# A ring of eight Wq slices, loads of Wq paced by x, and x tiles loaded as two column halves from two queues

**Profiler page.** One profiled execution on the slowest core, in us unless ns is written; L12 is line 12 of the kernel. 1 busy time (PEld: TensorE's weight loads), 2 busy tenths in 40 slices (PEclk: granted clock), 3 DMA queues, 4 the chain that ended last, 5 costly groups with the idle time before them and its releaser, 6 DMA issues.

```text
span 864.0 us, 11026 instructions; the slowest of 8 cores (860.4 to 864.0 us)
## 1 busy us (share of the span) xinstructions
PE 811.1 (94%) x4034; PEld 384.9 (45%) x4115; DVE 420.3 (49%) x495; ACT 234.7 (27%) x296; POOL 38.6 (4%) x73
## 2 busy tenths in 40 slices
PE   0489999999999999999999999999998999999997
PEld 0244544454444444444444444444443444444443
DVE  3551353021591366445574537462847877444443
ACT  3482545122211121111211111211143444480000
POOL 1001100000100000000000000000010000300000
PEclk9999999999999999999999999999999999999999
DMA  8858997060330651813716436002048452999541
GB/s 207 236 99 175 236 234 136 1 97 1 53 58 1 94 154 58 173 72 87 163 67 132 112 110 110 1 7 91 2 123 202 163 195 97 172 249 232 186 162 74
DMA packets 26068, 104.13 MB, mean 121 GB/s; under 512 B 2464, under 2 KB 6688, under 8 KB 19872
## 3 DMA queue, kind: packets, MB, share of 16 engines
q0 software_dynamic: 13056, 33.56, 25.5%
q1 hardware_dynamic: 12960, 69.86, 24.4%
HBM read 128.57 MB, written 8.39 MB: 159 GB/s over the span
## 4 chain that ended last, share of the span: by engine, by line
PE 87%; DMA 4%; DVE 3%; ACT 3%; issue 2%; another core or an unknown queue 0%; DVEq 0%; ACTq 0%; SPq 0%; POOLq 0%
PE pm L762 25%; PE pm L781 25%; PE pm L872 13%; PE pm L697 9%; PE pm L793 9%; PE kvp L733 2%; DMA xf<-x 2%; ACT xn L347 1%; PE kvp L793 1%; PE pt L680 1%; DMA WQ<-wq 1%; DMA m_cst<-consts 1%; DVE m_bst L464 1%; PE pt L718 1%; DVE m_dd L492 1%
## 5 line engine op out<-in xcount | busy, mean ns | idle before, releaser
L781 PE MATMUL pm<-WV,XT 128*128 128x512 bf16 x1000 | 228.2, 379 | 1.3
L762 PE MATMUL pm<-WK,XT 128*128 128x512 bf16 x1004 | 222.4, 379 | 1.1
L762 PEld LDWEIGHTS pm<-WK,XT 128*128 128x128 bf16 x1024 | 100.0, 98 | 119.9
L781 PEld LDWEIGHTS pm<-WV,XT 128*128 128x128 bf16 x1024 | 98.3, 98 | 110.5
L697 PE MATMUL pm<-XT,WQ 128*128 128x512 bf16 x498 | 113.4, 383 | 4.5 <-DVE XT L478 3.2
L492 DVE RECIPROCAL m_dd<-m_dd 128x512 f32<-128x512 f32 x32 | 107.3, 3352 | 3.3
L414 ACT ACTIVATE KS<-m_Kt,m_decf 128x512 bf16<-128x512 f32 x64 | 46.0, 721 | 194.9 <-DVE m_Kt L587 194.9
L872 PE MATMUL pm<-QO,XT 128*128 128x512 bf16 x438 | 96.5, 379 | 0.5
L587 DVE TENSOR_TENSOR m_Kt<-pm,m_bkB 128x512 f32<-128x512 f32 x64 | 43.8, 688 | 100.4 <-PE pm L762 99.7
L421 ACT CAST m_Vx<-pm 128x512 bf16<-128x512 f32 x64 | 37.7, 589 | 189.2 <-PE pm L781 185.8
L697 PEld LDWEIGHTS pm<-XT,WQ 128*128 128x128 bf16 x512 | 49.9, 99 | 62.8 <-issue 6.8
(11 more groups left out here) (89 smaller groups left out, 479.1 us busy)
## 6 DMA issues: line engine op xcount, KB each, us to landing
xf<-x SPq DMA_DIRECT2D x16, 1024.0 KB, 11.2
WM<-ws SPq DMA_DIRECT2D x16, 1024.0 KB, 5.7
WS<-ws SPq DMA_DIRECT2D x16, 1024.0 KB, 5.0
WQ<-wq POOLq DMA_DIRECT2D x16, 512.0 KB, 16.2
WK<-wk POOLq DMA_DIRECT2D x16, 512.0 KB, 16.5
WV<-wv POOLq DMA_DIRECT2D x16, 512.0 KB, 13.0
xres<-xT SPq DMA_DIRECT2D x16, 512.0 KB, 10.2
yT<-outF SPq DMA_DIRECT2D x16, 512.0 KB, 3.3
```

What stands on the lines that cost most here:

```text
L762: m = E.matmul(out=pm[u % 4][:, :], lhsT=XT[:, kc * SEQ + tc * 128:kc * SEQ + (tc + 1) * 128], rhs=WK[:, kc * 512:(kc + 1) * 512], start=( ...
L781: m = E.matmul(out=pm[u % 4][:, :], lhsT=XT[:, kc * SEQ + tc * 128:kc * SEQ + (tc + 1) * 128], rhs=WV[:, kc * 512:(kc + 1) * 512], start=( ...
```

**Timings so far.**

- time, median of 3 runs: 865.82 us (865.42 to 866.42)
- the profiled execution: 865.51 us, its span 864.0 us (slowest of 8 cores, 860.4 to 864.0)
- TensorE (PE) busy: 811.1 us, 94%
- VectorE (DVE) busy: 420.3 us, 49%
- ScalarE (ACT) busy: 234.7 us, 27%
- chain that ended last: PE 87%, DMA 4%, DVE 3%, ACT 3%, issue 2%
- x load, issue to landing: 11.2 us (median of 16)
- Wq load, issue to landing: 16.2 us (median of 16)

**Computes.**

```python
xn = layernorm(x)                              # x: (4, 2048, 2048) float32
Q = relu(xn @ Wq.T + bq) * decay               # 16 heads of 128
K = relu(xn @ Wk.T + bk) * decay
V = xn @ Wv.T + bv
KV = einsum('bhnd,bhne->bhde', K, V);  Ksum = K.sum(axis=2)
Z = 1 / (einsum('bhnd,bhd->bhn', Q, Ksum) + 1e-6)
s = (einsum('bhnd,bhde->bhne', Q, KV) * Z) @ Wo.T + bo
xn2 = layernorm(xn) * ln_weight + ln_bias
g = silu((xn2 @ sign(weight).T) * max(abs(weight)) * gamma + beta)
return x + s * g
```

**Patch.** The ring of Wq grows from four slices to eight, the ring of x tiles from three to four (the fourth lies in the region `SG`). An own x tile is loaded as two halves of 1,024 columns: the left one by SyncE, the right one by ScalarE, with a semaphore of its own. Wq slices 0 to 6 are asked for only when the x tile with the next number has its left half landed. Six query units instead of four stand before the wait for all eight own tiles, with the transposes of tiles 4 to 7 after units 1, 2, 4 and 5, and the evictions on ScalarE and VectorE are reordered to match. ScalarE's table for the square root is loaded by a dummy operation ahead of the first tile, and the exponential of the positions moves behind the eighth tile. Loads of later tiles, of Wk and of Wv are tied to other query units.

```diff
-NXF = 3
+NXF = 4
+NWQ = 8
+NQ0 = 6
 def q_unit(u):
-    if u < 8:
-        return u % 4, u // 4
-    return 4 + (u - 8) // 2, u % 2
+    if u < 2 * NQ0:
+        return u % NQ0, u // NQ0
+    return u // 2, u % 2
 def q_units_to(dq):
-    return 5 + dq if dq < 4 else 2 * dq + 2
+    return NQ0 + 1 + dq if dq < NQ0 else 2 * dq + 2
...
 # SyncE
 def load_x(i):
-    E.dma_start(out=xf[i % NXF][:, :], in_=ap["x"][i * 128:(i + 1) * 128, :]
+    E.dma_start(out=xf[i % NXF][:, 0:1024], in_=ap["x"][i * 128:(i + 1) * 128, 0:1024]
                 ).then_inc(sem[f"x{i % NXF}_in"], 16)
+    if i >= 8:
+        E.dma_start(out=xf[i % NXF][:, 1024:2048], in_=ap["x"][i * 128:(i + 1) * 128, 1024:2048]
+                    ).then_inc(sem[f"xb{i % NXF}_in"], 16)
...
 for i in range(8, TT):
-    E.wait_ge(sem["q_mm"], 5 + 2 * (i - 8))
+    E.wait_ge(sem["q_mm"], 6 + 2 * (i - 8))
...
 # GpSimd
-for dq in range(4):
-    load_q(dq)
...
-for dq in range(4, KC):
-    E.wait_ge(sem["q_mm"], q_units_to(dq - 4))
+for dq in range(NWQ):
+    if dq < 7:
+        E.wait_ge(sem[f"x{(dq + 1) % NXF}_in"], 16 * ((dq + 1) // NXF + 1))
+    load_q(dq)
+for dq in range(NWQ, KC):
+    E.wait_ge(sem["q_mm"], q_units_to(dq - NWQ))
     load_q(dq)
...
-    if 8 <= dq < 12:
-        load_k(0, dq - 8)
-E.wait_ge(sem["q_mm"], NU)
+    if dq >= 12:
+        load_k(0, dq - 12)
+E.wait_ge(sem["q_mm"], q_units_to(11))
 for j in range(4):
     load_v(0, j)
...
 # ScalarE
-E.wait_ge(sem["c_in"], 16)
-E.activation(out=decf[:, :], in_=cst[:, C_POS:C_POS + TT], func=AF.Exp, ...)
-normalise(0)
+def load_xb(i):
+    if i >= NXF:
+        E.wait_ge(sem["xnd"], i - NXF + 1)
+    E.dma_start(out=xf[i % NXF][:, 1024:2048], in_=ap["x"][i * 128:(i + 1) * 128, 1024:2048]
+                ).then_inc(sem[f"xb{i % NXF}_in"], 16)
+for i in range(NXF):
+    load_xb(i)
+E.wait_ge(sem["cst"], 1)
+E.sqrt(out=warm[:, :], in_=epsc[:, :])
+normalise(0)
 for i in range(1, 4):
     normalise(i)
+    load_xb(i + 3)
     trans_out(i - 1)
+load_xb(7)
 trans_out(3)
-for u in range(4):
-    normalise(4 + u)
-    q_out(u)
-    trans_out(4 + u)
+normalise(4); q_out(0); normalise(5); q_out(1); trans_out(4); normalise(6); q_out(2)
+trans_out(5); q_out(3); normalise(7); q_out(4); trans_out(6); q_out(5); trans_out(7)
+E.wait_ge(sem["c_in"], 16)
+E.activation(out=decf[:, :], in_=cst[:, C_POS:C_POS + TT], func=AF.Exp, ...)
...
 # VectorE
 for j in range(4):
+    if j == 2:
+        E.wait_ge(sem[f"xb{i % NXF}_in"], 16 * (i // NXF + 1))
     E.bn_stats(...)
...
-stats(4); scales(4)
-for i in range(5, 8):
-    stats(i); scales(i); trans_out(i - 1)
-trans_out(7)
+for i in range(4, 7):
+    stats(i); scales(i)
+trans_out(4); stats(7); trans_out(5); scales(7); trans_out(6); trans_out(7)
...
 # TensorE
-for u in range(4):
+for u in range(6):
     q(u)
-    transposes(4 + u)
+    if u in (1, 2, 4, 5):
+        transposes({1: 4, 2: 5, 4: 6, 5: 7}[u])
 E.wait_ge(sem["tea"], 8)
 E.wait_ge(sem["tev"], 8)
-for u in range(4, NU):
+for u in range(6, NU):
     q(u)
-    if u >= 11 and u % 2 and u < 27:
-        transposes(8 + (u - 11) // 2)
+    if u >= 13 and u % 2 and u < 29:
+        transposes(8 + (u - 13) // 2)
```

More of the change, by code:

```diff
@@ L30 @@
     ["c_in", "pos_in", "bk_in", "bv_in", "wk_in", "wv_in"]
-    + [f"x{i}_in" for i in range(NXF)] + [f"wq{i}_in" for i in range(4)]
+    + [f"x{i}_in" for i in range(NXF)] + [f"xb{i}_in" for i in range(NXF)] + [f"wq{i}_in" for i in range(NWQ)]
     + [f"ws{i}_in" for i in range(2)] + [f"wo{i}_in" for i in range(KC)]
@@ L73, in build_program @@
         QO = at("QO", (128, KC * TOWN), BF16, QO_O)
-        xf = [at(f"xf{i}", (128, D), F32, R1_O + 8192 * i) for i in range(NXF)]
-        xn = [at(f"xn{i}", (128, D), BF16, R1_O + 8192 * NXF + 4096 * i) for i in range(2)]
+        xf = [at(f"xf{i}", (128, D), F32, R1_O + 8192 * i if i < 3 else SG_O) for i in range(NXF)]
+        xn = [at(f"xn{i}", (128, D), BF16, R1_O + 24576 + 4096 * i) for i in range(2)]
         x2T = at("x2T", (128, KC * TOWN), BF16, R1_O)
@@ L81, in build_program @@
         WV = at("WV", (128, KC * 512), BF16, R3_O)
-        WQ = [at(f"WQ{i}", (128, D), BF16, R3_O + 4096 * i) for i in range(4)]
+        WQ = [at(f"WQ{i}", (128, D), BF16, R3_O + 4096 * i) for i in range(NWQ)]
         KS = at("KS", (128, TT * 512), BF16, R3_O + 16384)
@@ L99, in build_program @@
             ("sd", (128, TT), F32, 64), ("rstd", (128, TT), F32, 64), ("nmr", (128, TT), F32, 64),
-            ("r12", (128, 8), F32, 32), ("epsc", (128, 1), F32, 32), ("ks", (128, 4), F32, 32),
+            ("r12", (128, 8), F32, 32), ("epsc", (128, 1), F32, 32), ("warm", (128, 1), F32, 32), ("ks", (128, 4), F32, 32),
             ("maxg", (128, KC + 1), F32, 96), ("s11r", (1, 130), F32, 544), ("s11c", (128, 1), F32, 32),
@@ L110, in build_program @@
         cst, idb, decf, mv, sd, rstd, nmr = (misc[k] for k in ("cst", "idb", "decf", "mv", "sd", "rstd", "nmr"))
-        r12, epsc, ks, maxg, s11r, s11c, gsc, ones = (
-            misc[k] for k in ("r12", "epsc", "ks", "maxg", "s11r", "s11c", "gsc", "ones"))
+        r12, epsc, warm, ks, maxg, s11r, s11c, gsc, ones = (
+            misc[k] for k in ("r12", "epsc", "warm", "ks", "maxg", "s11r", "s11c", "gsc", "ones"))
         idf = cst[:, C_ID:C_ID + 128]
@@ L217, in load_x @@
             def load_x(i):
-                E.dma_start(out=xf[i % NXF][:, :], in_=ap["x"][i * 128:(i + 1) * 128, :]
+                E.dma_start(out=xf[i % NXF][:, 0:1024], in_=ap["x"][i * 128:(i + 1) * 128, 0:1024]
                             ).then_inc(sem[f"x{i % NXF}_in"], 16)
+                if i >= 8:
+                    E.dma_start(out=xf[i % NXF][:, 1024:2048], in_=ap["x"][i * 128:(i + 1) * 128, 1024:2048]
+                                ).then_inc(sem[f"xb{i % NXF}_in"], 16)
             load_x(0)
             E.dma_start(out=cst[:, :], in_=ap["consts"][:, :]).then_inc(sem["c_in"], 16)
-            load_x(1)
-            load_x(2)
-            for i in range(3, 8):
+            for i in range(1, NXF):
+                load_x(i)
+            for i in range(NXF, 8):
                 E.wait_ge(sem["xnd"], i - NXF + 1)
@@ L278, in load_q @@
             def load_q(dq):
-                E.dma_start(out=WQ[dq % 4][:, :], in_=ap["wq"][dq * 128:(dq + 1) * 128, :]
-                            ).then_inc(sem[f"wq{dq % 4}_in"], 16)
+                E.dma_start(out=WQ[dq % NWQ][:, :], in_=ap["wq"][dq * 128:(dq + 1) * 128, :]
+                            ).then_inc(sem[f"wq{dq % NWQ}_in"], 16)
             def load_k(dt, j):
@@ L298, in pool_prog @@
                          1.0).then_inc(sem["cst"], 1)
-            for dq in range(4, KC):
-                E.wait_ge(sem["q_mm"], q_units_to(dq - 4))
+            for dq in range(NWQ):
+                if dq < 7:
+                    E.wait_ge(sem[f"x{(dq + 1) % NXF}_in"], 16 * ((dq + 1) // NXF + 1))
                 load_q(dq)
-                if dq == 4:
+            for dq in range(NWQ, KC):
+                E.wait_ge(sem["q_mm"], q_units_to(dq - NWQ))
+                load_q(dq)
+                if dq == NWQ:
                     E.wait_ge(sem["exp"], 2)
@@ L381, in c21 @@
                 E.copy(out=gRaw[:, n * 512:(n + 1) * 512], in_=pm[b % 2][:, :]).then_inc(sem["c21"], 1)
+            def load_xb(i):
[8 more added lines that the diff above has]
+            normalise(0)
+            for i in range(1, 4):
+                normalise(i)
+                load_xb(i + 3)
+                trans_out(i - 1)
+            load_xb(7)
+            trans_out(3)
+            normalise(4)
+            q_out(0)
+            normalise(5)
+            q_out(1)
+            trans_out(4)
+            normalise(6)
+            q_out(2)
+            trans_out(5)
+            q_out(3)
+            normalise(7)
+            q_out(4)
+            trans_out(6)
+            q_out(5)
+            trans_out(7)
             E.wait_ge(sem["c_in"], 16)
@@ L385, in act_prog @@
                          scale=-1.0 / SEQ).then_inc(sem["exp"], 1)
-            normalise(0)
[L387 to L390, removed]
-            for u in range(4):
-                normalise(4 + u)
-                q_out(u)
-                trans_out(4 + u)
             E.wait_ge(sem["pos_in"], 16)
             E.activation(out=epsd[:, :], in_=epsd[:, :], func=AF.Exp, scale=1.0 / SEQ).then_inc(sem["exp"], 1)
-            for u in range(4, 10):
+            for u in range(6, 12):
                 q_out(u)
-            for s in range(5, KC):
-                if s <= 12:
-                    normalise(s + 3)
+            for s in range(6, KC):
+                if s <= 13:
+                    normalise(s + 2)
                 q_out(2 * s)
                 q_out(2 * s + 1)
-                if s <= 12:
-                    trans_out(s + 3)
+                if s <= 13:
+                    trans_out(s + 2)
             E.wait_ge(sem["r12"], 2)
@@ L560, in vec_prog @@
             trans_out(3)
-            stats(4)
-            scales(4)
```

(12 more changed lines are left out.)

**Estimate beforehand.** TensorE bounds the kernel (busy 94% of the span) except at the start, where it waits for normalised tiles; 8 us from an earlier first product and 1 us around the transposes give 865.8 - 9 = 857 us, range 853 to 861.5.

**Effect.** Change in run time: +0.22%.

The changed kernel takes 867.93 us (median of 20 runs) against 866.16 for the kernel before (20 runs); the ratio is 1.0022, with a 95% interval of 1.0014 to 1.0031. The forecast was 857.0 us.

The account below looks back on a forecast made before the run.

Parts of the forecast that it names:

- the forecast's sum: From the start to the end: first product 8 us earlier, 1 us gained around the transposes, 865.8 - 9 = 857 us.
- a gain there reaches the end: Behind the start: TensorE has hardly a wait, so the start's gain carries through, 865.8 - 9 = 857 us.
- The start: Up to the first query product: x goes first, fourth tile's statistics at about 21 us, product at 32 instead of 39.9.
- 46 us of DMA time, enough before about 55 us: Up to the seventh query product: eight x tiles and six Wq slices fit in time, without much slack.
- The rival in the prediction: Before the seventh product: Wq gets a third, 10 us a slice, product at 76 instead of 70, about 872 us; slower 0.05.

**Why the prediction was wrong.**

**Main cause.** The stretch between the first query product and the seventh is bounded by transfers of x tiles and Wq slices. The change loads x as column halves from two queues, and with them the transfers were slower between 30 and 40 us (200 to 216 GB/s against 242 to 248 with whole tiles); it also puts other loads beside the last Wq slices. With whole x tiles from one queue and the broadcasts of positions and biases moved behind the last x tile, all else as changed, the kernel took 856.58 us, 1.2% less than the kernel before; the change as it stands took 867.93. With the broadcasts alone moved it took 862.34, with whole tiles alone 861.06. The 856.58 us is what the forecast's sum gives (857.0), and its first product came at 31.1 to 32.6 us (forecast: 32), so the rest of the sum held.

**Where TensorE works, the forecast held.** It said that TensorE is hardly ever idle behind the start, so that a gain there reaches the end. Between the seventh product and the keys the trace shows nothing longer than 0.33 us of waiting on the slowest core (it was 0.6 before), and the core whose keys start first (164.1 us, before 169.8) also ends first, at 857.1 (before 862.8).

**The start came out smaller, by known terms.** The forecast put the first statistics at 6.7 us, the fourth tile's at 21, and the first product at 32. They came at 8.21, 24.01 and 34.57. The first tile was not early at all (8.00 before). With whole tiles and late broadcasts, where no Wq slice is asked for before the second tile has landed, its statistics start at 6.4 to 8.2 us over the cores (6.3 to 8.0 before), so it wasn't the Wq slices beside it that held it. With whole tiles the first product starts at 31.2 to 32.4 us: the halves cost 2 us already here. Pacing itself works: with all eight Wq slices asked for at the start, the first product came at 39.9 us or later and the kernel took 872.37.

**The step that failed: "46 us of DMA time, enough before about 55 us".** The forecast summed the transfers up to the seventh product, eight x tiles and six Wq slices, and two terms of this sum were mis-sized. The sixth slice landed at 62.1 us (mean over the cores); with the broadcasts moved at 55.3, with whole tiles at 55.9, with both at 49.9.

- *The price of x and Wq rows was that of whole rows from one queue.* With the halves on a second queue the sixteen engines were as full, but moved 200 to 216 GB/s between 30 and 40 us where whole tiles moved 242 to 248: on the slowest core 190 packets of either half of x and 188 of Wq in 10 us, against 229 of whole rows and 228. The right half of the eighth tile reached VectorE at 56.6 us on the slowest core, where the eighth tile's statistics could start at 45.1 with whole tiles. The Trainium skill, page "DMA: Bandwidth & Descriptors", section "Rules for kernel authors", says that spreading DMAs over several engines' queues doesn't help bandwidth. The trace agrees: from 25 to 40 us the slowest core moved 3.43 MB so, and the same core 3.77 MB with whole tiles (278 against 260 GB/s up to 30 us, 204 against 247 from there).
- *The broadcasts were left out.* Three loads, 1 MB written in all, were issued behind the eighth x tile. Before, they ran from about 52 to 59 us on the profiled core, with no other load beside them. The change moves their issue from 46 to 31 us and puts the last Wq slices beside them. While they ran, Wq sent 113 packets in 5 us on the slowest core; with them moved away it sent 213 on the same core. So the sixth slice let TensorE go only at 64.6 us on the slowest core, where the sum had it before about 55. The Trainium skill, page "DMA: Bandwidth & Descriptors", section "Queues, rings and completion order", says that each DMA engine takes turns between its queues, packet by packet. The trace agrees where three queues sent 188, 190 and 190 packets in 10 us, and Wq and the broadcasts 113 and 110 in 5.

**A late load costs twice: the wait, and a slower product behind it.** On the slowest core TensorE sat idle for 3.04 us until 51.05 and for 2.25 until 64.63, and the next product of 16 matmuls took 5.30 us each time instead of 3.62. The mean granted clock in that core's slices from 50 to 55 and from 65 to 70 us was 0.66, so a part of each was at the lower level (1.2 GHz) and not at full speed (2.4 GHz):

```profile
50.00:55.00 5.00, 3.95 (x17) 1.79 (x18) 2.00 (x5) 3.57 (x3) 0.15 (x1) 0.66 0.91 138
...
65.00:70.00 5.00, 5.00 (x21) 2.03 (x19) 0.00 (x0) 0.00 (x0) 0.00 (x0) 0.66 0.56 114
```

(The columns are the stretch, the busy time and instructions of TensorE, its weight loads, VectorE, ScalarE and GpSimd, then clock, DMA share and GB/s.) Twice 1.7 us came so on the slowest core.

**Slower, and not just no faster, since the slowest core counts.** On average over the cores the keys start at 167.7 us, 1 us earlier than before (168.6); on the slowest core they start at 171.0, 1.1 us later than the slowest before (169.8). The wait for transfers differed from core to core, and the spread of the cores grew from 3.6 to 8.4 us. With both causes away it was 3.1 us.

**The rival in the prediction** (x on two queues leaves Wq a third of the share, the sixth slice near 70 us, 872 us in all) named a part of the mechanism: Wq did get a third of the packets between 30 and 40 us. Its price was too high, since that third was half of the engines' time, and a slice of 0.52 MB took about 8 us (0.66 MB in 10 us), not 10; with whole tiles it took about 6.3 (0.83 MB). The broadcasts were not in it.

**What stays open.** Why transfers were slower with halves from two queues is not shown. The form alone does not set the rate: between 25 and 30 us the cores moved 278 to 293 GB/s with it (whole tiles: 249 to 265), and with all Wq slices asked for at the start the same two queues of halves moved 213 to 239 GB/s between 30 and 40 us. With both halves on one queue the rate was 228 to 255 GB/s, but with a larger part of it x, because the pacing left Wq's queue empty for some us, and the time was 866.30 us. That undoing the halves brings 6.9 us is measured; which part of the halves costs it, the second queue, the shorter rows or the late right half, isn't told apart.

**What to carry to other kernels.**

When loads are started earlier, list everything that the same queues will carry up to the deadline, also small loads that until now ran in a hole; they take turns with the one that is waited for. Take the price of a transfer from rows with the same row size, the same number of queues and the same neighbours, and look at GB/s at full DMA engines, not at their share: they were full in the slow and in the fast form. Do so in more than one stretch, since the better form of one stretch can be the worse one of the next. In a start that is bounded by transfers the cores can drift apart (here from 3.6 to 8.4 us), and the slowest sets the time.

**What the runs showed of the hardware that was not expected.**

- Full DMA engines don't move a fixed rate, not even with one form of loads: halves of x from two queues beside Wq moved 278 GB/s between 25 and 30 us and 204 between 30 and 40 on the same core, with a third of the bytes for Wq both times.
- Packets were shared one for one between queues that had loads under way (188, 190, 190; 228, 229; 113, 110). A count of 549 to 143 came from a stretch in which one queue stood empty; where both halves of x came from one queue and Wq sent all the time, it was 287 to 238.
- A broadcast of one row to 128 partitions is a dear load. In the kernel before, the profiled core had only broadcasts under way between 53 and 60 us, and 0.56 MB of them took 77.0% of the sixteen engines, 5.4 us; a plain x tile of 1.05 MB takes about 3.2 us of them (24.4% of 864 us for 69.86 MB).
